# State-space layer on one core: the sequence tiles reach token order by SBUF transfers and square transposes on the vector engine

## The chip, the cores and the metric

The kernel runs on one core of a Trainium2 chip. The metric is device time in microseconds (us) of one execution; the kernel before takes 1616.34 us (median of three runs, 1615.97 to 1617.44). The engines are named as in the profile: PE is the matrix engine (PEld its weight loads), DVE the vector engine, ACT the scalar engine, POOL GpSimd, and SP the engine that issues the DMAs here.

## The reference, cut to what matters

The layer is a Mamba-2 block beside a small feed-forward branch, on two sequences of 512 tokens with 512 features. The part that the change touches is the scan over 128 heads of 64 channels:

```python
hs, Bx, Cx = jnp.split(hBC, [INTER, INTER + G * N], axis=-1)      # after conv and silu
X = (hs * dt[..., None]).reshape(b, nchunk, CH, H, P)
M = Gm * Lmat.transpose(0, 2, 3, 4, 1)
Y_diag = jnp.einsum('bclsh,bcshp->bclhp', M, X)
states = jnp.einsum('bclhn,bclhp->bchpn', B_decay, X)
Y_off = jnp.einsum('bclhn,bchpn->bclhp', Cc, prev_states) * sdo[..., None]
y = (Y_diag + Y_off).reshape(b, L, H, P) + D_res                   # D_res = D * hs
xg = scan_out * jax.nn.silu(gate)
```

The projection and the convolution leave hs with channels on the partitions and tokens along the row. The two products that contract over tokens (Y_diag and states) need X with tokens on the partitions, so each tile of hs has to be turned.

## The kernel before

Stage one normalises x, computes dt and the feed-forward branch; stage two makes B and C for eight groups; stage four is the output projection with the group norm. The change lies in **stage three**, which runs over 64 tiles t of 128 channels (two heads), each with two batches b of 512 tokens (four chunks of 128). The loop variable n of every engine's program counts rounds: in round n the engines convolve tile n, scan tile n-1 and finish tile n-2. Each engine has its own program in a fixed order, and semaphores join them. A helper `after(engine, name, u)` waits until step u = 2t + b of that name is done.

In round n the orders are:

- **PE**: `fill(n, 0, b)` for both batches (projection of hs, 24 matmuls of 512 columns), `states(n-1, b)`, `fill(n-1, 1, b)` (projection of the gate, 24 matmuls), `outputs(n-1, b)`, and then `turn_hs(n, b)`: four 128x128 transposes per batch through the identity into PSUM (L831). `states` waits for `decay` on POOL.
- **ACT**: `drop(n-1, 0)` (eight activations), `tap_next(n, 0)` (first tap, L252), `exps(n-1, 0)`, `drop(n-1, 1)`, `tap_next(n, 1)`, `first_state(n-1, b)`, `exps(n-1, 1)`, the weight split `split_hi`, `silu_hs(n, 0)` (L273), `silu_gate(n-1, b)` (L909), `silu_hs(n, 1)`, and a table load.
- **DVE**: `skip(n-2, 0)`, `skip(n-2, 1)` (L985), `scale_hs(n-1, 0)`, `scale_hs(n-1, 1)` (L953, reads the turned tile in PSUM and times dt into `xd`), `conv(n, 0)` (three taps, L260), `mix(n-1, 0)` (L962), `carry(n-1, 0)`, `carry(n-1, 1)` (L976), `mix(n-1, 1)`, `conv(n, 1)`.
- **POOL**: `decay(n-1, b)` (L1026, `xd` to `xw`), `gating(n-2, b)` (L1043, in place in `yg`), `scale_c(n-1, b)` (L1035), `split_lo` (L157).
- **SP**: `cs_for(n, 1)`, `cs_for(n, 0)` (L779, waits for the drops of the round), `store(n-2, b)` of `yg` (L784), `growth(n, b)` (L772), and `load_pair`, the weights of a later tile (L148).

The convolution, the silu and the skip term all use one tile `hs` in token order. `yg` has one buffer per batch, so `skip` waits until the store of the tile before has landed.

Of the kernel before, what the change touches and what calls it, by code (L numbers as in the profile page):

```python
# [22 lines left out]
ALU = mybir.AluOpType  # L23
# [30 lines left out]
WARM = 28  # L54

# [8 lines left out]
def layer_kernel(nc, x, w_pairs, w_dt, params, dt_bias, a_log, norm_w, w_out,  # L64
# [6 lines left out]
    with ExitStack() as top:  # L71
# [48 lines left out]
        with ExitStack() as front:  # L120
# [75 lines left out]
            hs = sb("hs", [P, 2, BATCH, SEQ])  # L196
            gate = sb("gate", [P, 2, BATCH, SEQ])
# [66 lines left out]
            def conv(dve, t, q, b):  # L264

                u = t * 2 + b
                dve.wait_ge(s["tap0"], at("tap0", u))
                taps_rest(dve, hs[:, q % 2, b], hs_bank[:, b], par_of(t), s["taps"], at("taps", u - 1))
# [97 lines left out]
            def _(act):  # L366
# [126 lines left out]
                for b in range(BATCH):  # L493
                    act.wait_ge(s["filled"], at("filled", b))
                    tap_first(act, hs[:, 0, b], hs_bank[:, b], par_of(0), s["tap0"])
# [237 lines left out]
            with ExitStack() as three:  # L733
                sb, _ = alloc(three)
                xd = sb("xd", [P, BATCH, NC, P])
# [8 lines left out]
                y_bank = [bank[:, 4 + b].rearrange("p (c l) -> p c l", l=CH) for b in range(BATCH)]  # L744
                turn_bank = [bank[:, 6 + b].rearrange("p (c l) -> p c l", l=CH) for b in range(BATCH)]
                state_bank = turn_bank
# [18 lines left out]
                def _(sp):  # L765
# [15 lines left out]
                    def store(t, b):  # L781

                        sp.wait_ge(s["gated"], at("gated", t * 2 + b))
                        sp.dma_start(gated_dram[t, :, bass.ts(b, SEQ)], yg[:, b]).then_inc(gated_stored[b], 16)  # L784

                    for b in range(BATCH):
                        cs_for(0, b)
# [23 lines left out]
                def _(pe):  # L811
# [14 lines left out]
                    def turn_hs(t, b):  # L826
                        u = t * 2 + b
                        after(pe, "hs_ready", u)
                        after(pe, "prev_steps", u - 2)
                        for c in range(NC):  # L830
                            last = pe.transpose(turn_bank[b][:, c], hs[:, t % 2, b, bass.ts(c, CH)], ident[:])  # L831
                        last.then_inc(s["hs_turned"], 1)

                    def states(t, b):
                        u = t * 2 + b
                        after(pe, "xd_ready", u)
                        after(pe, "xw_ready", u)
                        for c in range(NC - 1):
# [20 lines left out]
                    for b in range(BATCH):  # L859
                        turn_hs(0, b)  # L860
                    for n in range(1, TILES + 1):
# [11 lines left out]
                        if n < TILES:  # L873
                            for b in range(BATCH):
                                turn_hs(n, b)

                @block.scalar
                def _(act):
# [20 lines left out]
                    def tap_next(t, b):  # L899
                        u = t * 2 + b  # L900
                        after(act, "filled", u)
                        after(act, "skip_added", u - 4)
                        tap_first(act, hs[:, t % 2, b], hs_bank[:, b], par_of(t), s["tap0"])

                    def silu_gate(t, b):
                        u = t * 2 + b
                        act.wait_ge(gate_filled, u + 1)
                        after(act, "gated", u - 4)
# [38 lines left out]
                def _(dve):  # L947
                    def scale_hs(t, b):
                        u = t * 2 + b
                        after(dve, "hs_turned", u)  # L950
                        after(dve, "y_full", u - 2)
                        after(dve, "xw_ready", u - 2)
                        dve.tensor_tensor(by_head(xd[:, b]), by_head(turn_bank[b]),  # L953
# [25 lines left out]
                    def skip(t, b):  # L979
# [3 lines left out]
                        if t:  # L983
                            dve.wait_ge(gated_stored[b], t * 16)
                        dve.scalar_tensor_tensor(yg[:, b], hs[:, t % 2, b],  # L985
                                                 par[:, t, W_D:W_D + 1],
                                                 y_bank[b].rearrange("p c l -> p (c l)"),
# [13 lines left out]
                    for n in range(1, TILES + 1):  # L1001
                        if n >= 2:
                            for b in range(BATCH):
                                skip(n - 2, b)
                        for b in range(BATCH):
# [15 lines left out]
                def _(pool):  # L1021
# [17 lines left out]
                    def gating(t, b):  # L1039
# [3 lines left out]
                        pool.tensor_tensor(yg[:, b], yg[:, b], gate[:, t % 2, b], ALU.mult).then_inc(s["gated"], 1)  # L1043

                    for n in range(1, TILES + 1):
                        for b in range(BATCH):
                            decay(n - 1, b)
                        if n >= 2:
                            for b in range(BATCH):
                                gating(n - 2, b)  # L1050
# [272 lines left out]
```

## Time and profile before

| | |
|---|---|
| median of three runs | 1616.34 us |
| the profiled execution | 1616.02 us |
| its span, first to last instruction | 1614.2 us |
| PE busy | 1593.4 us, 99% of the span |
| DVE busy | 1206.4 us, 75% |
| ACT busy | 1199.6 us, 74% |
| POOL busy | 818.2 us, 51% |
| DMA queue of SP | 45.4% of 16 engines' span |

Stage three runs from 183.6 us to about 1240 us. A busy share is an average over stages; the timeline of one round shows the order in which the engines wait for each other. The durations in the timeline overlap slightly on one engine, as the next instruction starts before the last has drained; the distance from start to start is what an instruction takes of the engine.

### The profile page before, as it was taken

How to read it: one execution, taken by the hardware profiler on the slowest of the kernel's cores; microseconds unless marked ns; L12 is line 12 of the kernel's file. 1: busy time of each engine (PE TensorE's matmuls, PEld its weight loads, DVE VectorE, ACT ScalarE, POOL GpSimd, SP SyncE). 2: the span in 40 equal slices, each digit the busy share in tenths (PEclk: the TensorE clock that was granted, in tenths of full speed). 3: DMA queues.
4: the chain of work that ended last, by engine and by line, in shares of the span. 5: the costliest groups of instructions: out<-in, count | busy, mean ns of one | idle time of the engine just before them, and what ended most of it. 6: DMA issues, size and time to landing. Idle time of an engine off the chain costs nothing. (4 is left out here: it accounts for less than half of the span.)

```text
span 1614.2 us, 28676 instructions
## 1 busy us (share of the span) xinstructions
PE 1593.4 (99%) x10460; PEld 1350.7 (84%) x10460; DVE 1206.4 (75%) x2040; ACT 1199.6 (74%) x2348; POOL 818.2 (51%) x495
## 2 busy tenths in 40 slices
PE   8999999999999999999999999999997999999999
PEld 6788888888888888888888888888886888888887
DVE  6877667676776777676776767676767899988886
ACT  4675688888888888888888888888887454444442
POOL 2253377676767677676767677776765000000000
PEclk9999999999999999999999999999999999999999
DMA  3022355555464645555464645455456633443321
GB/s 127 27 91 66 115 160 185 175 167 193 154 205 147 203 155 180 181 171 189 154 206 149 202 154 188 172 170 189 156 219 224 243 127 130 156 157 110 125 105 53
DMA packets 125899, 253.43 MB, mean 157 GB/s; under 512 B 8768, under 2 KB 44736, under 8 KB 123584
## 3 DMA queue, kind: packets, MB, share of 16 engines
q1 hardware_dynamic: 125760, 251.59, 45.4%
q8 instruction: 85, 1.39, 0.3%
q14 instruction: 54, 0.44, 0.1%
HBM read 212.76 MB, written 38.80 MB: 156 GB/s over the span
## 5 line engine op out<-in xcount | busy, mean ns | idle before, releaser
L59 PE MATMUL bank<-x_hi,w_hi 128*128 128x512 f32 x1152 | 462.3, 401 | 0.0
L61 PE MATMUL bank<-x_hi,w_lo 128*128 128x512 f32 x1152 | 449.6, 390 | 0.0
L60 PE MATMUL bank<-x_lo,w_hi 128*128 128x512 f32 x1152 | 448.5, 389 | 0.0
L260 DVE SCALAR_TENSOR_TENSOR hs<-bank,par,hs 128x511 f32<-128x511 f32 (+2 forms) x384 | 287.1, 748 | 176.1 <-ACT hs L252 167.1
L885 ACT ACTIVATE em<-rows,cs_tok 128x128 f32<-128x128 f32 x1024 | 312.0, 388 | 3.8 <-DMA rows<-cs_rows 3.8
L1035 POOL TENSOR_TENSOR cg<-grow,c_ch 128x768 f32<-128x768 f32 x128 | 295.7, 2335 | 3.5 <-DMA grow<-cs_grow 3.5
L157 POOL TENSOR_TENSOR w_lo<-w_raw,w_hi 128x1024 fp32r<-128x1024 f32 x73 | 223.7, 3064 | 105.5 <-ACT w_hi L153 105.4
L61 PEld LDWEIGHTS bank<-x_hi,w_lo 128*128 128x128 f32 x1152 | 216.3, 188 | 46.3
L60 PEld LDWEIGHTS bank<-x_lo,w_hi 128*128 128x128 f32 x1152 | 217.1, 188 | 40.7 <-issue 0.5
L59 PEld LDWEIGHTS bank<-x_hi,w_hi 128*128 128x128 f32 x1152 | 217.0, 188 | 40.5 <-issue 0.5
L1026 POOL TENSOR_TENSOR xw<-xd,to_end 128x384 f32<-128x384 f32 x128 | 104.1, 835 | 258.8 <-DVE xd L953 258.8
L962 DVE TENSOR_TENSOR em<-em,cb 128x1024 f32<-128x1024 f32 x128 | 187.4, 1464 | 1.1 <-ACT em L891 1.1
L985 DVE SCALAR_TENSOR_TENSOR yg<-hs,par,bank 128x512 f32<-128x512 f32 x128 | 95.3, 747 | 117.7 <-PE bank L855 70.5
L252 ACT ACTIVATE hs<-bank,par 128x512 f32<-128x512 f32 x128 | 98.9, 773 | 112.8 <-PE bank L61 112.8
L851 PE MATMUL bank<-em,xd 128*64 128x128 f32 x2048 | 180.5, 276 | 1.8 <-POOL cg L1035 1.8
L1043 POOL TENSOR_TENSOR yg<-yg,gate 128x512 f32<-128x512 f32 x128 | 164.9, 1310 | 1.6 <-DVE yg L985 1.6
L855 PE MATMUL bank<-cg,prev 128*64 128x128 f32 x1536 | 149.3, 273 | 0.0
L1151 ACT ACTIVATE rms<-rms 128x1 f32<-128x1 f32 x64 | 13.0, 203 | 180.0 <-DVE rms L1184 180.0
L851 PEld LDWEIGHTS bank<-em,xd 128*64 128x64 f32 x2048 | 121.6, 137 | 24.6 <-issue 24.6
L891 ACT ACTIVATE em<-em 128x1024 f32<-128x1024 f32 x128 | 134.9, 1054 | 0.0
L976 DVE SCALAR_TENSOR_TENSOR prev<-prev,whole,bank 128x64 f32<-128x64 f32 x512 | 115.3, 277 | 17.4 <-ACT prev L897 12.5
L1224 DVE TENSOR_REDUCE g_red<-g_sq 128x128 f32<-128x1024 f32 x64 | 126.5, 1977 | 0.0
(167 smaller groups left out, 2729.8 us busy)
## 6 DMA issues: line engine op xcount, KB each, us to landing
rows<-cs_rows SPq DMA_DIRECT2D x128, 512.0 KB, 5.6
grow<-cs_grow SPq DMA_DIRECT2D x128, 384.0 KB, 7.1
w_raw<-w_pairs SPq DMA_DIRECT2D x73, 512.0 KB, 5.0
gated<-yg SPq DMA_DIRECT2D x128, 256.0 KB, 6.1
g_raw<-gated SPq DMA_DIRECT2D x15, 2048.0 KB, 8.1
cb<-w_out SPq DMA_DIRECT2D x16, 1024.0 KB, 7.1
cb<-x SPq DMA_DIRECT2D x4, 512.0 KB, 5.3
x_plus_ffn<-m_sb SPq DMA_DIRECT2D x8, 256.0 KB, 2.0
```

Source lines behind the costliest of these rows:

```text
L59: pe.matmul(out, a_hi, b_hi, start=first, stop=False)
L60: pe.matmul(out, a_hi, b_lo, start=False, stop=False)
L61: return pe.matmul(out, a_lo, b_hi, start=False, stop=last)
L157: pool.tensor_tensor(w_lo[:, slot], w_raw[:], w_hi[:, slot].bitcast(F32), ALU.subtract).then_inc(ring["lo"], 1)
L260: dve.scalar_tensor_tensor(dst[:, back:], bank[:, 0:SEQ - back], now[:, TAPS - 1 - back:TAPS - back], dst[:, back:], ALU.mult, ALU.add).th ...
L851: last = pe.matmul(y_bank[b][bass.ts(h, HD), c], xd[:, b, c, bass.ts(h, HD)], em[:, b, h, c], start=True, stop=c == 0)
L855: last = pe.matmul(y_bank[b][bass.ts(h, HD), c], prev[:, b, c - 1, bass.ts(h, HD)], cg[:, b, h, c - 1], start=False, stop=True)
L885: act.activation(em[:, b, h, c], rows[:, b, h, bass.ts(c, CH)], ACT.Relu, scale=-1.0, bias=cs_at(t, b, c, h)).then_inc(s[DROPS[b]], 1)
L891: act.activation(em[:, b], em[:, b], ACT.Exp, scale=-1.0).then_inc(s["exp_done"], 1)
L962: dve.tensor_tensor(em[:, b].rearrange("p h c l -> p h (c l)"), em[:, b].rearrange("p h c l -> p h (c l)"), cb[:, b, q:q + 1].rearrange("p ...
L1035: pool.tensor_tensor(cg[:, b].rearrange("p h c l -> p h (c l)"), grow[:, b], c_ch[:, t % G, b:b + 1].rearrange("p b c l -> p b (c l)").to_ ...
L1043: pool.tensor_tensor(yg[:, b], yg[:, b], gate[:, t % 2, b], ALU.mult).then_inc(s["gated"], 1)
```

## The change

Three tiles of memory replace one. The taps and their sum now go to `hs_pre`; the silu reads `hs_pre` and writes `hs` with each chunk of 128 tokens cut in four squares of 32, square number j outermost (`SQ` = 32, `SQS` = 4). When the silu of both batches of a tile is done, SP issues four SBUF-to-SBUF transfers (`spread`), one per j: square j of all 128 channels (256 values of each, both batches) goes to the 32 partitions from 32j on in `hs_rows`, four channels to a partition. DVE then turns each batch with one instruction of 32x32 transposes (`turn_hs`) into `xd`, and `scale_hs` multiplies `xd` in place by dt. PE's eight transposes per tile are gone; its `outputs` write their PSUM bank in the new token order, and `skip` reads it so.

On DVE a round now begins `skip(n-2, 0)`, `turn_hs(n-1, 0)`, `scale_hs(n-1, 0)`, `skip(n-2, 1)`, `turn_hs(n-1, 1)`, `scale_hs(n-1, 1)`. POOL takes `gating(n-2, b)` ahead of `decay(n-1, b)`, batch by batch, and writes its result, back in token order, into the tile `gate`, from which it is stored; `skip` thus no longer waits for a store. SP takes `cs_for(n, 0)` ahead of the stores, `cs_for(n, 1)` behind them, and `spread(n)` between `growth` and `load_pair`.

```diff
             def silu_hs(act, t, par_t, b):
                 u = t * 2 + b
                 act.wait_ge(s["taps"], at("taps", u))
-                act.activation(hs[:, par_t, b], hs[:, par_t, b], ACT.Silu).then_inc(s["hs_ready"], 1)
+                after(act, "skip_added", u - 4)
+                act.activation(hs_in_order(par_t, b), squares(hs_pre[:, b]), ACT.Silu).then_inc(s["hs_ready"], 1)
...
+                    def spread(t):
+
+                        after(sp, "hs_ready", 2 * t + 1)
+                        after(sp, "hs_turned", 2 * t - 1)
+                        for j in range(SQS):
+                            sp.dma_start(hs_rows[bass.ts(j, SQ)].rearrange("p i b x -> p i (b x)"),
+                                         hs[:, t % 2, j].rearrange("p b x -> p (b x)")).then_inc(hs_spread, 16)
+
+                    spread(0)
...
                         if n < TILES:
-                            for b in reversed(range(BATCH)):
-                                cs_for(n, b)
+                            cs_for(n, 0)
                         if n >= 2:
                             for b in range(BATCH):
                                 store(n - 2, b)
+                        if n < TILES:
+                            cs_for(n, 1)
...
                         if n < TILES:
                             for b in range(BATCH):
                                 growth(n, b)
+                            spread(n)
...
-                    def turn_hs(t, b):
-                        u = t * 2 + b
-                        after(pe, "hs_ready", u)
-                        after(pe, "prev_steps", u - 2)
-                        for c in range(NC):
-                            last = pe.transpose(turn_bank[b][:, c], hs[:, t % 2, b, bass.ts(c, CH)], ident[:])
-                        last.then_inc(s["hs_turned"], 1)
-
                     def states(t, b):
                         u = t * 2 + b
                         after(pe, "xd_ready", u)
                         after(pe, "xw_ready", u)
+                        after(pe, "prev_steps", u - 2)
...
+                    def turn_hs(t, b):
+                        u = t * 2 + b
+                        dve.wait_ge(hs_spread, (t + 1) * SQS * 16)
                         after(dve, "y_full", u - 2)
                         after(dve, "xw_ready", u - 2)
-                        dve.tensor_tensor(by_head(xd[:, b]), by_head(turn_bank[b]),
+                        dve.transpose(xd[:, b].rearrange("p c (q i) -> p i c q", q=SQ),
+                                      hs_rows[:, :, b].rearrange("p i (c s) -> p i c s", s=SQ)).then_inc(s["hs_turned"], 1)
+
+                    def scale_hs(t, b):
+                        u = t * 2 + b
+                        after(dve, "hs_turned", u)
+                        dve.tensor_tensor(by_head(xd[:, b]), by_head(xd[:, b]),
...
-                        if t:
-                            dve.wait_ge(gated_stored[b], t * 16)
-                        dve.scalar_tensor_tensor(yg[:, b], hs[:, t % 2, b],
+                        after(dve, "gated", u - 2)
+                        dve.scalar_tensor_tensor(yg[:, b].rearrange("p (j x) -> p j x", j=SQS), hs[:, t % 2, :, b],
...
                     for n in range(1, TILES + 1):
-                        if n >= 2:
-                            for b in range(BATCH):
+                        for b in range(BATCH):
+                            if n >= 2:
                                 skip(n - 2, b)
-                        for b in range(BATCH):
+                            turn_hs(n - 1, b)
                             scale_hs(n - 1, b)
...
-                        pool.tensor_tensor(yg[:, b], yg[:, b], gate[:, t % 2, b], ALU.mult).then_inc(s["gated"], 1)
+                        pool.tensor_tensor(squares(gate[:, t % 2, b]), yg[:, b].rearrange("p (j c s) -> p j c s", c=NC, s=SQ),
+                                           squares(gate[:, t % 2, b]), ALU.mult).then_inc(s["gated"], 1)
 
                     for n in range(1, TILES + 1):
                         for b in range(BATCH):
+                            if n >= 2:
+                                gating(n - 2, b)
                             decay(n - 1, b)
-                        if n >= 2:
-                            for b in range(BATCH):
-                                gating(n - 2, b)
```

## Rows read from the trace of the kernel before

**Rows 1.** Busy times on the page, and the granted clock in 40 slices.
```profile
PE 1593.4 (99%) x10460; PEld 1350.7 (84%) x10460; DVE 1206.4 (75%) x2040; ACT 1199.6 (74%) x2348; POOL 818.2 (51%) x495
...
PEclk9999999999999999999999999999999999999999
```

**Rows 2.** Busy time by stretch: one round, under the head of the view.
```profile
core 0: us, PE busy (x) PEld busy (x) DVE busy (x) ACT busy (x) POOL busy (x), PEclk, DMA share, GB/s
704.42:720.92 16.50, 16.50 (x128) 14.14 (x126) 11.59 (x21) 14.41 (x31) 11.89 (x8) 1.00 0.52 176
```

**Rows 3.** Timeline of PE's weight loads in one round: start, length, what.
```profile
704.39 0.19 PEld L59 LDWEIGHTS bank<-x_hi,w_hi 128*128 128x128 f32 x1
...
710.04 0.42 PEld L851 LDWEIGHTS bank<-em,xd 128*64 128x64 f32 x8 [0.35 <-issue]
...
713.25 0.86 PEld L831 LDWEIGHTS bank<-ident,hs 128*128 128x128 f32 x8 [0.17 <-issue]
714.08 0.19 PEld L59 LDWEIGHTS bank<-x_hi,w_hi 128*128 128x128 f32 x1
...
719.43 1.54 PEld L839 LDWEIGHTS bank<-xw,b_tok 128*128 128x128 f32 x12
720.89 0.19 PEld L59 LDWEIGHTS bank<-x_hi,w_hi 128*128 128x128 f32 x1
```

**Rows 4.** Timeline of DVE in the round from 713 us.
```profile
713.37 0.75 DVE L985 SCALAR_TENSOR_TENSOR yg<-hs,par,bank 128x512 f32<-128x512 f32 x1 [0.56 <-PE bank L855]
714.03 1.28 DVE L953 TENSOR_TENSOR xd<-bank,dt 128x512 f32<-128x512 f32 x2
717.95 2.31 DVE L260 SCALAR_TENSOR_TENSOR hs<-bank,par,hs 128x511 f32<-128x511 f32 x3 [2.63 <-ACT hs L252]
720.18 1.64 DVE L962 TENSOR_TENSOR em<-em,cb 128x1024 f32<-128x1024 f32 x1
722.06 1.87 DVE L976 SCALAR_TENSOR_TENSOR prev<-prev,whole,bank 128x64 f32<-128x64 f32 x8 [0.24 <-ACT prev L897]
723.85 1.22 DVE L962 TENSOR_TENSOR em<-em,cb 128x1024 f32<-128x1024 f32 x1
724.98 2.31 DVE L260 SCALAR_TENSOR_TENSOR hs<-bank,par,hs 128x511 f32<-128x511 f32 x3
```

**Rows 5.** Timeline of ACT at the end of that round.
```profile
725.93 1.31 ACT L909 ACTIVATE gate<-bank 128x512 f32<-128x512 f32 x2
727.33 0.63 ACT L273 ACTIVATE hs<-hs 128x512 f32<-128x512 f32 x1
```

**Rows 6.** Timeline of POOL in that round.
```profile
714.80 1.63 POOL L1026 TENSOR_TENSOR xw<-xd,to_end 128x384 f32<-128x384 f32 x2 [3.98 <-DVE xd L953]
716.38 2.56 POOL L1043 TENSOR_TENSOR yg<-yg,gate 128x512 f32<-128x512 f32 x2
718.89 4.64 POOL L1035 TENSOR_TENSOR cg<-grow,c_ch 128x768 f32<-128x768 f32 x2
```

**Rows 7.** Timeline of SP's issues: two stores in one row.
```profile
722.32 0.94 SPq L784 DMA_DIRECT2D gated<-yg  x2
```

**Rows 8.** DMA issues: count, KB each, median us from issue to landing.
```profile
x_plus_ffn<-m_sb SPq DMA_DIRECT2D x8, 256.0 KB, 2.0
...
cs_rows<-xn SPq DMA_DIRECT2D x1, 512.0 KB, 2.6
...
nw<-norm_w SPq DMA_DIRECT2D x1, 32.0 KB, 1.8
```

**Rows 9.** First and last start of the scaling, view of its line.
```profile
L953 DVE TENSOR_TENSOR xd<-bank,dt x128: 678/681/685, 185.5 to 1226.1; 128x512 f32<-128x512 f32 x128
```

**Rows 10.** Groups by form: a reduction reading by columns, a contiguous operation.
```profile
L1224 DVE TENSOR_REDUCE g_red<-g_sq 128x128 f32<-128x1024 f32 x64 | 126.5, 1977 | 0.0
...
L1220 DVE TENSOR_TENSOR g_lo<-g_raw,g_hi 128x1024 fp32r<-128x1024 f32 x62 | 75.5, 1218 | 1.4 <-ACT g_hi L1164 1.4
```

**Rows 11.** Waits by engine and line: total us, times, longest.
```profile
DVE yg L985 <- DMA gated<-yg: 47.2, 37, 2.1
```

More of the change, by code:

```diff
@@ L54 @@
 WARM = 28
+SQ = 32
+SQS = CH // SQ
 def mm3(pe, out, a_hi, a_lo, b_hi, b_lo, first, last):
@@ L195, in layer_kernel @@
             c_ch = sb("c_ch", [P, G, BATCH, NC - 1, CH])
-            hs = sb("hs", [P, 2, BATCH, SEQ])
-            gate = sb("gate", [P, 2, BATCH, SEQ])
+            hs = sb("hs", [P, 2, SQS, BATCH, NC * SQ])
+            hs_pre = sb("hs_pre", [P, BATCH, SEQ])
+            hs_rows = sb("hs_rows", [P, P // SQ, BATCH, NC * SQ])
             two = ExitStack()
@@ L267, in conv, with hs_in_order @@
                 dve.wait_ge(s["tap0"], at("tap0", u))
-                taps_rest(dve, hs[:, q % 2, b], hs_bank[:, b], par_of(t), s["taps"], at("taps", u - 1))
+                taps_rest(dve, hs_pre[:, b], hs_bank[:, b], par_of(t), s["taps"], at("taps", u - 1))
+            squares = lambda a: a.rearrange("p (c j s) -> p c j s", j=SQS, s=SQ)
+            def hs_in_order(par_t, b):
+                return hs[:, par_t, :, b].rearrange("p j (c s) -> p c j s", s=SQ)
             def silu_hs(act, t, par_t, b):
@@ L494, in _ @@
                     act.wait_ge(s["filled"], at("filled", b))
[L495 removed]
+                    tap_first(act, hs_pre[:, b], hs_bank[:, b], par_of(0), s["tap0"])
                 keep_b(G - 1)
@@ L734, in layer_kernel @@
                 sb, _ = alloc(three)
+                gate = sb("gate", [P, 2, BATCH, SEQ])
                 xd = sb("xd", [P, BATCH, NC, P])
@@ L743, in layer_kernel @@
                 grow_loaded = [sem(f"grow_loaded{b}") for b in range(BATCH)]
-                y_bank = [bank[:, 4 + b].rearrange("p (c l) -> p c l", l=CH) for b in range(BATCH)]
-                turn_bank = [bank[:, 6 + b].rearrange("p (c l) -> p c l", l=CH) for b in range(BATCH)]
-                state_bank = turn_bank
+                y_bank = [bank[:, 4 + b].rearrange("p (j c s) -> p c j s", c=NC, s=SQ) for b in range(BATCH)]
+                state_bank = [bank[:, 6 + b].rearrange("p (c l) -> p c l", l=CH) for b in range(BATCH)]
+                hs_spread = sem("hs_spread")
                 head = lambda a, t: a[:, :, bass.ds(t * 2, 2)].rearrange("p c (h o) -> p c h o", o=1)
@@ L901, in tap_next @@
                         after(act, "filled", u)
-                        after(act, "skip_added", u - 4)
-                        tap_first(act, hs[:, t % 2, b], hs_bank[:, b], par_of(t), s["tap0"])
+                        after(act, "hs_ready", u - 2)
+                        tap_first(act, hs_pre[:, b], hs_bank[:, b], par_of(t), s["tap0"])
                     def silu_gate(t, b):
@@ L907, in silu_gate @@
                         act.wait_ge(gate_filled, u + 1)
-                        after(act, "gated", u - 4)
+                        if t >= 2:
+                            act.wait_ge(gated_stored[b], (t - 1) * 16)
                         act.activation(gate[:, t % 2, b], gate_bank[:, b], ACT.Silu).then_inc(s["gate_ready"], 1)
@@ L947, in _ @@
                 def _(dve):
+                    def turn_hs(t, b):
+                        u = t * 2 + b
+                        dve.wait_ge(hs_spread, (t + 1) * SQS * 16)
+                        after(dve, "y_full", u - 2)
+                        after(dve, "xw_ready", u - 2)
+                        dve.transpose(xd[:, b].rearrange("p c (q i) -> p i c q", q=SQ),
+                                      hs_rows[:, :, b].rearrange("p i (c s) -> p i c s", s=SQ)).then_inc(s["hs_turned"], 1)
                     def scale_hs(t, b):
@@ L1042, in gating @@
                         after(pool, "gate_ready", u)
-                        pool.tensor_tensor(yg[:, b], yg[:, b], gate[:, t % 2, b], ALU.mult).then_inc(s["gated"], 1)
+                        pool.tensor_tensor(squares(gate[:, t % 2, b]), yg[:, b].rearrange("p (j c s) -> p c j s", c=NC, s=SQ),
+                                           squares(gate[:, t % 2, b]), ALU.mult).then_inc(s["gated"], 1)
                     for n in range(1, TILES + 1):
                         for b in range(BATCH):
+                            if n >= 2:
+                                gating(n - 2, b)
                             decay(n - 1, b)
-                        if n >= 2:
-                            for b in range(BATCH):
-                                gating(n - 2, b)
                         for b in range(BATCH):
```

10 lines of the change are left out of this document (2 added, 8 removed).

## The prediction

> **What bounds the kernel now.** I read the busy times and the granted clock first: PE is busy for 99% of the span at the full clock [rows 1]. A busy PE need not be the limit, so I then read one round of stage three: PE 16.50 us of 16.50, ACT 14.41, POOL 11.89, DVE 11.59 [rows 2]. The first and last start of the scaling give the mean round: (1226.1 - 185.5 - 0.6) / 63 = 16.51 us, the 0.6 being the distance of the two batches [rows 4, 9]. In PE's timeline one kind of work follows the other with gaps of 0.17 and 0.35 us [rows 3]. The other engines wait for PE: DVE stands 2.63 us for the first tap, which waits for the fill [rows 4], POOL 3.98 us for the scaled tile [rows 6]. So PE's list of work sets the round, and what leaves that list is worth its length, until another loop is longer. A sum of busy times shows no such loop; it takes the waits in their order.
>
> **What leaves PE.** The eight transposes start at 713.25 and the next fill's weights at 714.08 [rows 3]: 0.83 us of a round. With nothing else in the way the round is 16.51 - 0.83 = 15.68 us.
>
> **What the change adds, and the loop that it closes.** Before, the turn of tile n stands at the end of PE's round and needs only the silu of that tile, which ended 1.8 us ahead (727.96 less a round is 711.45 [rows 5], against 713.25 [rows 3]). After, the turn passes through SP, the DMA queue and DVE, and DVE's first work of the round (turn, scaling) waits for the last work of its own round before (the taps of batch 1) by way of ACT and the four transfers. DVE is in order: behind the turn stand the scaling, the second skip, the taps of batch 0, the mix, the carry, the mix and the taps of batch 1, and everybody else waits for one of these. Nothing overlaps the transfers on DVE but `skip(n-2, 0)` (0.75 us). I follow the loop from the moment T at which the transfers have landed, by distances from start to start:
>
> - turn of batch 0: no row shows it. The nearest contiguous operation of that size is the scaling, 0.68 us [rows 9]; I take 0.70, since the scaling behind it waits for its end.
> - scaling 0.60 (714.03 to 714.63, half of the pair less its overlap), second skip 0.66 (713.37 to 714.03), second turn 0.70, second scaling 0.60 [rows 4]: with the first turn 3.26 us.
> - taps of batch 0: 717.95 to 720.18, 2.23. Mix of batch 0: 1.64 (without the 0.24 of waiting behind it). Carry: 722.06 to 723.85, 1.79. Mix of batch 1: 1.13. Taps of batch 1: 2.31 [rows 4]. Together 9.10.
> - silu of batch 1: the taps end at 727.29, the silu at 727.96 [rows 4, 5]: 0.67.
>
> That is 3.26 + 9.10 + 0.67 = 13.03 us. The second scaling now has both inputs in SBUF and runs beside the gating on POOL. The mix shows what such company costs: 1.64 us where `scale_c` ran beside it (POOL from 718.89 to 723.5) against 1.22 where it did not [rows 4, 6], 0.42 for 1024 elements, so 0.2 for 512. I add it: 13.23.
>
> **The transfers.** From the end of the silu SP needs about 0.03 us, then issues four. A pair of issues takes 0.94 us, so one follows another after 0.48 [rows 7]: the last starts 1.44 us later. No row is an SBUF-to-SBUF transfer. The nearest are 32 KB in 1.8 us, 256 KB from SBUF in 2.0, 512 KB in 2.6 [rows 8]. From the last two, 256 KB cost 0.6 us and the fixed part is 1.4, so a lone 128 KB would take 1.7: lower end 0.03 + 1.44 + 1.7 = 3.17. If the four run at half that rate one behind the other, since each lands on only 32 partitions: 0.03 + 1.4 + 4 x 0.6 = 3.83, the upper end. I take 3.5, the middle, which is also the last issue with the row of 256 KB. Below 1.4 us of fixed time nothing in the rows speaks for.
>
> On the width of the target the Trainium skill has a rule that speaks against this change (SBUF — State Buffer, section "Door 1: The DMA port swizzle"): partitions 0 to 31 reach 8 of the 16 ports, and a transfer onto them was measured at 189 GB/s where 128 partitions gave 328. By that rule the wait is near the 3.83 above and the time 1653 us. No row here shows a transfer onto few partitions.
>
> **The sum.** Round = 13.23 + 3.5 = 16.73 us, longer than PE's 15.68 and 0.22 longer than now. Over 63 rounds +13.9 us. At the start of stage three the first tile's transfers begin at about 184.0 and land 3.5 us later, where the scaling now starts at 185.54 [rows 9]: +1.9. The last round has the same tail. 1616.02 (the profiled execution's own time, 0.3 under the median, so no correction) + 15.8 = 1631.8: **1632 us**.
>
> **What is costed at nothing, and its cover.** The second loop runs through POOL, PE and ACT: from T, decay 0 ends at 2.2, the second gating (1.28 [rows 6]) at 3.5 and decay 1 at 4.3; then states of batch 1 (half of 719.43 to 720.89, 0.73), the gate's fills (704.39 to 710.04, 5.65) [rows 3], half of 1.31 for its silu and 0.63 for the silu of hs [rows 5]: 12.0 with the hops, against 13.2 on DVE. So about 1 us covers a slower gating (its new order of elements), the silu's new order of writing and the moved gating; beyond that they count in full. PE has 5.35 us of fills (714.08 to 719.43) before the states and will wait for batch 1 about 1 us a round. `load_pair` now stands behind the transfers, some 2.5 us later; its split comes 11 us after it. `cs_for(n, 1)` stands behind the stores, which by then are 1 us past their gating; `growth` is issued 9 us after T at the latest, so its data are through before the transfers start. The four transfers add 512 KB to a round at a DMA share of 0.52 [rows 2]. The wait of the skip for a store, 47.2 us in all [rows 11], goes; it lay in DVE's slack and gives nothing. PSUM written in blocks of 32 tokens: nothing.
>
> **The rivals.**
> (a) **The wait is short and the round ends faster.** The transfers land at the lower end, 3.17, and the scaling meets no contention: 13.03 + 3.17 = 16.20 us, 63 x -0.31 + 1.9 = -17.6: 1598 us, and 1585 if a transfer inside SBUF lands 0.2 us sooner still. For it: no transfer goes to DRAM, where all rows of stores end. Against: 512 KB in small pieces on 32 partitions each. The break-even is a wait of 3.3 us.
> (b) **PE still sets the round:** 63 x -0.83 = -52.3, 1564 us. It needs the whole wait in 15.68 - 13.23 = 2.45 us, less than the issues and the fixed part of a landing together (1.44 + 1.4). Little speaks for it.
> (c) **The turn itself is slow, and the kernel is clearly slower.** It writes `xd` with a step of four elements. The only DVE operation with a long step, the reduction that reads by columns, takes 1977 ns for 1024 elements where a contiguous one takes 1218 [rows 10]: a factor of 1.62. With it a turn is 1.14 instead of 0.70, two of them +0.88: round 17.61, 63 x 1.10 + 1.9 = +71: 1687 us. It decides from a turn of about 0.9 us on. Against: that row's step is 512 bytes, this one's 16.
> The Trainium skill (SBUF — State Buffer, the same section) says that accesses that cross to a new 16-byte line each pay a penalty, and each write of the turn does. That is the mechanism of (c); the trace has the reduction's 1977 ns, and nothing at 16 bytes.
> (d) **Even:** between (a) and the forecast, a round within 0.05 us of 16.51.
>
> **How the numbers follow.** Forecast (the chain through DVE with a wait of 3.4 to 3.9 and a plain turn, 1620 to 1660): 0.38, of which about 0.15 for transfers at half rate. (a) 0.29. (b) 0.05. (c) 0.17. (d) 0.11. Faster 0.34, same 0.11, slower 0.55; a difference of 0.2%, 3 us, is about the least that a measurement of this kernel can tell from none. Both signs hold much of the chance, so the range for 8 in 10 must reach over (a) and to (c): 1583 to 1692. It leaves out (b) and the far end of (c). The forecast's own range is 1620 to 1660.
>
> **What would show it.** In the after trace: no L831 on PE; PE waits about 1 us a round ahead of the states of batch 1, for `xw` on POOL; DVE waits about 3.4 us a round at the turn of batch 0 (0.67 + 3.5 - 0.75), released by the DMA into `hs_rows`, and not at L260 for the first tap; the turn takes 0.70 us; the taps of batch 1 end straight before the silu of batch 1; SP's four issues lie 0.48 us apart, and the last lands 3.5 us after that silu. If PE shows no waits, (b) holds and the loop is wrong. If the turn takes over 0.9 us, (c). If the wait at the turn is over 4 us and the turn is short, transfers at half rate or queued behind others are the cause. If POOL's gating takes over 2 us, the second loop binds and the sum is off by that.

## The result, and the profile after

The changed kernel takes 1971.66 us (median of four runs, 1970.76 to 1973.02) against 1616.24 for the kernel before (with a fourth run of it, so not quite the 1616.34 given above): a ratio of 1.220, 95% interval 1.218 to 1.222. It was forecast slower, at 1632 us with 1692 as the upper bound: the sign is right, the size is far off, and the time lies outside the range. The profiled execution has a span of 1969.1 us.

The page after: busy times and the granted clock, to be read against [rows 1].

```profile
PE 1696.4 (86%) x9948; PEld 1394.3 (71%) x9948; DVE 1483.7 (75%) x2168; ACT 1214.1 (62%) x2348; POOL 767.4 (39%) x495
...
PEclk9999888888988888888888988889888979999999
```

PE is busy for 103 us more than before although the transposes left it, and its clock is no longer full. The mean round, from the first and last start of the scaling, is (1580.3 - 190.5 - 2.4) / 63 = 22.02 us instead of 16.51. One round of DVE, against [rows 4]:

```profile
805.69 1.09 DVE L964 STREAM_TRANSPOSE xd<-hs_rows 128x512 f32<-128x512 f32 x1 [5.68 <-DMA hs_rows<-hs]
806.82 0.69 DVE L970 TENSOR_TENSOR xd<-xd,dt 128x512 f32<-128x512 f32 x1
807.43 0.74 DVE L1001 SCALAR_TENSOR_TENSOR yg<-hs,par,bank 128x512 f32<-128x512 f32 x1
808.09 1.10 DVE L964 STREAM_TRANSPOSE xd<-hs_rows 128x512 f32<-128x512 f32 x1
809.22 0.97 DVE L970 TENSOR_TENSOR xd<-xd,dt 128x512 f32<-128x512 f32 x1
810.12 2.30 DVE L263 SCALAR_TENSOR_TENSOR hs_pre<-bank,par,hs_pre 128x511 f32<-128x511 f32 x3
812.34 1.63 DVE L979 TENSOR_TENSOR em<-em,cb 128x1024 f32<-128x1024 f32 x1
813.89 1.86 DVE L993 SCALAR_TENSOR_TENSOR prev<-prev,whole,bank 128x64 f32<-128x64 f32 x8
815.67 3.42 DVE L979 TENSOR_TENSOR em<-em,cb 128x1024 f32<-128x1024 f32 x1
819.01 2.31 DVE L263 SCALAR_TENSOR_TENSOR hs_pre<-bank,par,hs_pre 128x511 f32<-128x511 f32 x3
822.15 0.75 DVE L1001 SCALAR_TENSOR_TENSOR yg<-hs,par,bank 128x512 f32<-128x512 f32 x1 [0.83 <-PE bank L870]
827.62 1.11 DVE L964 STREAM_TRANSPOSE xd<-hs_rows 128x512 f32<-128x512 f32 x1 [4.73 <-DMA hs_rows<-hs]
```

From one turn of batch 0 to the next 21.93 us pass. From the turn to the taps of batch 1 DVE waits for nothing; 0.83 us at the skip lie beside the transfers, and the turn then waits 4.73 us for the DMA into `hs_rows` (5.68 a round earlier). So the loop is the forecast one. Besides the longer wait, two things in it are not as forecast: the turn takes 1.10 us, and the second mix (815.67) takes 3.42 us where the first takes 1.63. POOL in the same stretch, against [rows 6]:

```profile
807.59 0.83 POOL L1042 TENSOR_TENSOR xw<-xd,to_end 128x384 f32<-128x384 f32 x1 [6.22 <-DVE xd L970]
808.38 1.27 POOL L1059 TENSOR_TENSOR gate<-yg,gate 128x512 f32<-128x512 f32 x1
810.27 0.83 POOL L1042 TENSOR_TENSOR xw<-xd,to_end 128x384 f32<-128x384 f32 x1 [0.63 <-DVE xd L970]
811.06 4.60 POOL L1051 TENSOR_TENSOR cg<-grow,c_ch 128x768 f32<-128x768 f32 x2
815.61 2.39 POOL L159 TENSOR_TENSOR w_lo<-w_raw,w_hi 128x1024 fp32r<-128x1024 f32 x1
```

The weight split on POOL begins at 815.61, 0.06 us ahead of the second mix, and ends at 818.00; the mix ends 1.09 us later, a little less than the 1.22 us that the second mix takes in [rows 4]. In the kernel before, [rows 6] merge the two `scale_c` of a round; the view of their line, of the two rounds from 702.4 to 720.7, tells them apart (ns, shortest, median and longest):

```profile
L1035 POOL TENSOR_TENSOR cg<-grow,c_ch x4: 1844/2338/2848, 702.4 to 720.7; 128x768 f32<-128x768 f32 x4
```

The first of a round takes 1.84 us and the second, from 720.7 on, 2.8. The first ends at 720.73, and the mix that began at 720.18 ends at 721.82, again 1.09 us later. ACT's timeline has the silus, against [rows 5]:

```profile
820.46 0.60 ACT L920 ACTIVATE gate<-bank 128x512 f32<-128x512 f32 x1 [2.13 <-PE bank L63]
821.35 0.63 ACT L283 ACTIVATE hs<-hs_pre 128x512 f32<-128x512 f32 x1 [0.29 <-DVE hs_pre L263]
```

And SP's queue has the four issues, against [rows 7]:

```profile
822.00 2.49 SPq L802 DMA_DIRECT2D hs_rows<-hs  x4
```

The silu of batch 1 ends at 821.98 and the turn begins at 827.62: the transfers take 5.64 us of the round. The issues stand 0.62 us apart, not 0.48. What SP issues next, `load_pair` with 512 KB at 824.53, starts while they are under way; no run leaves it out, so its part in the 5.64 us is open. On the page the transfers land late too (KB each, us from issue to landing):

```profile
hs_rows<-hs SPq DMA_DIRECT2D x256, 128.0 KB, 3.4
```

### The profile page after: what moved, and what is told of

It reads as the page before. It is cut to its first block and busy times, and to the rows that moved or that the text cites. A ratio compares the mean times of both kernels' runs of the same rounds, so it can differ in the third digit from the quotient of the medians.

```text
span 1969.1 us, 28099 instructions
## 1 busy us (share of the span) xinstructions
PE 1696.4 (86%) x9948; PEld 1394.3 (71%) x9948; DVE 1483.7 (75%) x2168; ACT 1214.1 (62%) x2348; POOL 767.4 (39%) x495
## 5 line engine op out<-in xcount | busy, mean ns | idle before, releaser
L61 PE MATMUL bank<-x_hi,w_hi 128*128 128x512 f32 x1152 | 506.6, 440 | 2.3 <-PEq L740 2.3
L964 DVE STREAM_TRANSPOSE xd<-hs_rows 128x512 f32<-128x512 f32 x128 | 141.0, 1101 | 348.9 <-DMA hs_rows<-hs 348.9
L854 PE MATMUL bank<-xw,b_tok 128*128 128x128 f32 x768 | 158.0, 359 | 253.2 <-DVE xd L970 159.8
L854 PEld LDWEIGHTS bank<-xw,b_tok 128*128 128x128 f32 x768 | 130.0, 250 | 290.0 <-DVE xd L970 283.5
L979 DVE TENSOR_TENSOR em<-em,cb 128x1024 f32<-128x1024 f32 x128 | 319.9, 2499 | 0.0
L263 DVE SCALAR_TENSOR_TENSOR hs_pre<-bank,par,hs_pre 128x511 f32<-128x511 f32 (+2 forms) x384 | 285.8, 744 | 12.6 <-ACT hs_pre L255 3.5
L1059 POOL TENSOR_TENSOR gate<-yg,gate 128x512 f32<-128x512 f32 x128 | 163.9, 1280 | 274.3 <-DVE yg L1001 274.3
L159 POOL TENSOR_TENSOR w_lo<-w_raw,w_hi 128x1024 fp32r<-128x1024 f32 x73 | 176.2, 2414 | 69.3 <-ACT w_hi L155 69.3
L907 ACT ACTIVATE prev<-bank 128x128 f32<-128x128 f32 x128 | 35.5, 278 | 236.7 <-PE bank L854 236.4
L920 ACT ACTIVATE gate<-bank 128x512 f32<-128x512 f32 x128 | 76.0, 595 | 131.5 <-PE bank L63 131.1
```

Source lines behind the costliest of these rows:

```text
L61: pe.matmul(out, a_hi, b_hi, start=first, stop=False)
L159: pool.tensor_tensor(w_lo[:, slot], w_raw[:], w_hi[:, slot].bitcast(F32), ALU.subtract).then_inc(ring["lo"], 1)
L263: dve.scalar_tensor_tensor(dst[:, back:], bank[:, 0:SEQ - back], now[:, TAPS - 1 - back:TAPS - back], dst[:, back:], ALU.mult, ALU.add).th ...
L854: last = pe.matmul(state_bank[b][:, c], b_tok[:, b, c, t % G], xw[:, b, c], start=True, stop=True)
L979: dve.tensor_tensor(em[:, b].rearrange("p h c l -> p h (c l)"), em[:, b].rearrange("p h c l -> p h (c l)"), cb[:, b, q:q + 1].rearrange("p ...
L1059: pool.tensor_tensor(squares(gate[:, t % 2, b]), yg[:, b].rearrange("p (j c s) -> p c j s", c=NC, s=SQ), squares(gate[:, t % 2, b]), ALU.m ...
```

## The experiments

Where nothing else is said, an experiment is an edit of the changed kernel, and its round is the mean of 63, reckoned from the scaling's first and last start as above. A single time stands against 1614 to 1616 us for the kernel before.

### The transfers left out

```diff
-                            spread(n)
...
-                        dve.wait_ge(hs_spread, (t + 1) * SQS * 16)
+                        dve.wait_ge(hs_spread, SQS * 16)
```

> The changed kernel without its transfers after the first tile: the vector engine turns the same rows of hs_rows every round, so the scan works on wrong data, and nothing waits for a DMA. Theory A (the loop through DVE and the transfers sets the round of 21.95 us): DVE alone has 16.3 us of work from one turn to the next in the profile after (4.43 turn, scaling and skip, 2.22, 1.55, 1.78, 3.34 for the second mix, 2.30, and 0.66 for the first skip), so the round falls to 16.3 us if the second mix stays at 3.4 us, or to PE's 15.7 if it goes back to 1.2: 1615 or 1577 us. PE's granted clock is back at 1.0. Theory B (only the wait for the DMA is new; the turns and the mix cost nothing): 1564 us with DVE waiting for PE as before the change.

Measured: 1571.06 us, 43 us under the kernel before, with a round of 15.72 us. The view by stretch has PE busy throughout at full clock (columns as in [rows 2]):

```profile
400.00:1000.00 600.00, 600.00 (x4429) 508.53 (x4428) 539.16 (x841) 550.45 (x1149) 457.41 (x268) 1.00 0.58 185
```

In DVE's timeline the second mix is short:

```profile
812.64 1.22 DVE L978 TENSOR_TENSOR em<-em,cb 128x1024 f32<-128x1024 f32 x1
```

So turns, scalings in SBUF and the new order cost nothing by themselves while nothing waits for a DMA; they become costs because the loop over the transfers puts them on the path. Both theories allowed a time near this one, so the time does not choose between them; that DVE would stay at 16.3 us is refuted: the 3.4 us of the mix belong to the place at which it falls, not to the operation.

### POOL's weight split behind the second mix

```diff
                         if n < TILES:
+                            after(pool, "m_ready", (n - 1) * 2 + 1)
                             split_lo(pool, n + 1 + G, (n + 1) % 2)
```

> POOL begins the subtraction of the weight split only when DVE's second mix is done. Theory A1 (DVE's operation with two SBUF inputs stands still until POOL's operation that began 0.06 us earlier has ended): the second mix goes from 3.4 us back to 1.2, the round falls by 2.2 us to 19.8 as long as DVE's loop binds, 1832 us; if the chain over PE at its lower clock and the gate's silu is next (it ends 0.25 us ahead of the taps in the slower rounds), less, 1860 to 1950 us. Theory A2 (the second mix is slow for another reason, the DMA traffic or its operands): the mix stays at 3.4 us and the time at 1971 us.

Measured: 1882.76 us, in the second band of A1, with a round of 20.65. The second mix is 1.22 us again, which settles A1 against A2. But the round fell by 1.37 us and not by 2.2. The taps of batch 1 now end about 820.4, and the silu behind them starts only at 821.04, as the gate's silu stands ahead of it in ACT's order and waits for PE. In DVE's timeline of this kernel the mix stands at its own length, and DVE now waits for PE at the first skip:

```profile
816.99 1.22 DVE L979 TENSOR_TENSOR em<-em,cb 128x1024 f32<-128x1024 f32 x1
...
822.24 0.75 DVE L1001 SCALAR_TENSOR_TENSOR yg<-hs,par,bank 128x512 f32<-128x512 f32 x1 [1.80 <-PE bank L870]
```

ACT's timeline has the gate's silu and its wait:

```profile
820.55 0.60 ACT L920 ACTIVATE gate<-bank 128x512 f32<-128x512 f32 x1 [2.13 <-PE bank L63]
```

### The same transfers onto all 128 partitions

```diff
-                            sp.dma_start(hs_rows[bass.ts(j, SQ)].rearrange("p i b x -> p i (b x)"),
+                            sp.dma_start(hs_rows[:, j].rearrange("p b x -> p (b x)"),
```

> The same four transfers of 128 KB with pieces of 1 KB, but each onto the 128 partitions that it comes from, so hs_rows is in the wrong order and the output too. Theory P (few partitions make the transfers slow): the last transfer lands about 1 us sooner and the round falls by that, 1905 to 1920 us. Theory Q (the four issues of 0.62 us, the first byte and the receipt make the 5.6 us): within 0.1 us a round, 1965 to 1975 us.

Measured: 1868.07 us, a round of 20.43. The landing went from 3.4 to 2.1 us for the same bytes in the same pieces, and from the silu's end (816.82, with SP's first issue at 816.84) to the turn at 820.79 it is 3.97 us instead of 5.64. The page's DMA issues, then DVE's timeline at the turn:

```profile
hs_rows<-hs SPq DMA_DIRECT2D x256, 128.0 KB, 2.1
```

The turn:

```profile
820.79 1.12 DVE L964 STREAM_TRANSPOSE xd<-hs_rows 128x512 f32<-128x512 f32 x1 [3.98 <-DMA hs_rows<-hs]
```

Theory P holds, and with 1.67 us in the rounds shown (1.59 in the mean round) the width of the target is worth more than it said.

### PE kept busy

```diff
+                        after(pe, "prev_steps", u - 2)
+                        for _ in range(6 + b):
+                            pe.matmul(state_bank[b][:, NC - 1], ident[:], tri[:], start=True, stop=True)
                         after(pe, "xd_ready", u)
                         after(pe, "xw_ready", u)
-                        after(pe, "prev_steps", u - 2)
```

> PE runs six and seven small matmuls (ident by tri, into an unused quarter of the state bank) before it waits for the scaled tile of batch 0 and 1. Theory A (DVE's loop sets the round, PE's clock costs nothing): the granted clock of stage three goes from 0.89 to near 1.0 and the time stays within 1%, 1955 to 1990 us. Theory C (the lower clock of PE is what costs, as the page shows 103 us more of PE busy time in spite of the transposes that left): the time falls by 80 us or more.

Measured: 1973.87 us at a granted clock of 0.96 in the stretch from 400 to 1000 us, against 0.89, and a round of 22.08. The lower clock of PE costs the changed kernel nothing.

### Late weight split and a busy PE together

Both edits just shown, in one kernel.

> The late weight split and PE's filler matmuls together. In the run with the late split alone the round fell by 1.5 us and not 2.2, to 20.3, and the silu of batch 1 waited 2.1 us for PE's gate fills, which took 7.2 us at a clock of 0.92. Theory C2 (once the mix is short, the chain over PE binds, through its lower clock): with the clock kept up those fills take 5.7 us, DVE's loop binds again, the round is 19.8 us, 1825 to 1845 us. Theory E (POOL's later weight split or something else holds the second chain): no gain over the late split alone, 1875 to 1890 us.

Measured: 1839.22 us, a round of 19.95, at a full clock in the view by stretch:

```profile
400.00:1000.00 600.00, 574.93 (x4271) 492.04 (x4272) 419.29 (x663) 440.13 (x903) 334.93 (x211) 1.00 0.59 172
```

With PE kept busy the late split is worth 2.13 us a round (22.08 to 19.95), without it 1.37. So C2: the clock costs nothing while DVE's loop is longer, and 0.7 us a round, 44 us in all, once that loop is shorter.

### The turn written without a step

```diff
-                        dve.transpose(xd[:, b].rearrange("p c (q i) -> p i c q", q=SQ),
+                        dve.transpose(xd[:, b].rearrange("p c (i q) -> p i c q", q=SQ),
```

> The turn writes its 32 values next to each other instead of four elements apart, so the channels of xd are in the wrong order and the output too. Theory S (the step of 16 bytes makes the turn 1.10 us where 0.70 was forecast): the turn takes 0.7 us and the round falls by 0.8, 1920 us. Theory T (a turn of 512 elements takes 1.10 us in any order): 1.1 us and 1965 to 1975 us.

Measured: 1946.23 us. The turn is 0.71 us, as Theory S has it, but the round fell by 0.39 us and not by 0.8, so the time lies between the two theories. The second scaling took half of what the turns gave: it now meets the gating of POOL earlier and takes 1.37 us instead of 0.97. DVE's timeline has the turn and the second scaling:

```profile
816.64 0.71 DVE L964 STREAM_TRANSPOSE xd<-hs_rows 128x512 f32<-128x512 f32 x1 [5.66 <-DMA hs_rows<-hs]
...
819.39 1.37 DVE L970 TENSOR_TENSOR xd<-xd,dt 128x512 f32<-128x512 f32 x1
```

### The four transfers in another order

```diff
-                        for j in range(SQS):
+                        for j in (0, 2, 1, 3):
```

> The same four transfers in the order of squares 0, 2, 1, 3, so that one after another goes to the lower and the upper 64 partitions. Theory P2 (two transfers in a row onto the same half of the partitions share its ports): landings shorter, the wait at the turn falls by 0.3 to 1 us, 1910 to 1955 us. Theory P3 (each transfer is slow by itself on its 32 partitions, whatever comes before it): within 0.15 us a round, 1962 to 1980 us.

Measured: 1973.64 us, the round 22.07, the landing 3.4 us as before. The order makes no difference (P3).

### One transfer in place of four

```diff
-                        for j in range(SQS):
-                            sp.dma_start(hs_rows[bass.ts(j, SQ)].rearrange("p i b x -> p i (b x)"),
-                                         hs[:, t % 2, j].rearrange("p b x -> p (b x)")).then_inc(hs_spread, 16)
+                        sp.dma_start(hs_rows[:].rearrange("p i b x -> p (i b x)"),
+                                     hs[:, t % 2].rearrange("p j b x -> p (j b x)")).then_inc(hs_spread, 16)
```

> In the changed kernel one transfer of 512 KB, each partition to itself in pieces of 4 KB, takes the place of the four; hs_rows is in the wrong order and the output too. With four transfers the time from the end of the silu to the turn was 5.64 us, with four onto all partitions 3.97. If the issues are the rest of it (four at 0.62 us, so the last goes out 1.9 us late), one transfer takes 2.6 to 2.9 us as the row of 512 KB before, the round falls to 19.0 to 19.3 us, 1785 to 1805 us. If the bytes are the rest, 3.5 to 4 us and 1850 to 1870 us.

Measured: 1820.48 us, a round of 19.71. The issue stands at 812.47, straight behind the silu, and the turn at 815.72: 3.27 us, between the two expectations. SP's queue has the one issue:

```profile
812.47 0.47 SPq L801 DMA_DIRECT2D hs_rows<-hs  x1
```

DVE's timeline has the turn behind it:

```profile
815.72 1.10 DVE L963 STREAM_TRANSPOSE xd<-hs_rows 128x512 f32<-128x512 f32 x1 [2.65 <-DMA hs_rows<-hs]
```

The 5.64 us are thus 3.27 for one wide transfer, 0.70 for making it four, and 1.67 for 32 partitions each; the mean rounds of the three kernels (22.02, 20.43, 19.71) lie 1.59 and 0.72 us apart.

### Taps and silus ahead of the mixes

```diff
                         if n < TILES:
                             conv(dve, n, n, 0)
+                            conv(dve, n, n, 1)
                         mix(n - 1, 0)
                         for b in range(BATCH):
                             carry(n - 1, b)
                         mix(n - 1, 1)
-                        if n < TILES:
-                            conv(dve, n, n, 1)
```

On ACT the order becomes exps, weight split, silu of hs for both batches, first states, gate silus; on SP the transfers stand ahead of `growth`.

> The taps and the silu of both batches of tile n come before the mix and the carry of tile n-1 on DVE and before the first states and the gate's silus on ACT, and SP issues the four transfers ahead of growth. Theory A (the loop turn, ..., taps of batch 1, silu, transfers sets the round): mix, carry and mix (6.7 us in the profile after) leave that loop and run while the transfers do. It is then 5.64 + 8.95 (turns, scalings, second skip, both taps) + 0.67 = 15.3 us, PE's 15.7 binds or nearly, and DVE's own list is about 15: a round of 15.7 to 16.5 us, 1565 to 1620 us, with PE's clock back at 1.0. Theory D (the transfers and the work they add are too much in any order; 16.3 us of DVE work with the blocked mix): a round over 17 us, above 1650 us.

Measured: 1713.53 us, ratio 1.061 (1.059 to 1.063), a round of 17.98. DVE's wait for the DMA fell from about 5 us to 1.06, so the loop over the transfers is what the order removes. But the forecast for it missed by 1.5 us a round, and the time lies in the band of theory D (above 1650 us), so this run alone does not refute D. What its trace shows is POOL in DVE's way again, now at the first mix. DVE's timeline has the first mix:

```profile
809.36 3.19 DVE L979 TENSOR_TENSOR em<-em,cb 128x1024 f32<-128x1024 f32 x1
```

POOL's has the weight split begun just ahead of it:

```profile
809.06 2.40 POOL L159 TENSOR_TENSOR w_lo<-w_raw,w_hi 128x1024 fp32r<-128x1024 f32 x1 [0.76 <-ACT w_hi L155]
```

PE's weight loads have the wait that this gives:

```profile
813.51 0.45 PEld L866 LDWEIGHTS bank<-em,xd 128*64 128x64 f32 x8 [2.10 <-DVE em L979]
```

The mix begins 0.30 us behind POOL's weight split, ends 1.09 us after it, and PE waits 2.10 us for it.

### The weight split between the mixes, and behind both

```diff
+                            after(pool, "m_ready", (n - 1) * 2 + 0)
                             split_lo(pool, n + 1 + G, (n + 1) % 2)
```

> Taps first, as in the run before, and POOL begins the subtraction of the weight split only when the mix of batch 0 is done. In that run the first mix took 3.19 us beside the subtraction that began 0.30 us ahead of it, and PE stood 2.10 us ahead of the outputs waiting for it. Theory A1 (a DVE operation with two SBUF inputs stands still until POOL's running operation ends, and that held the round at 17.9): the first mix takes 1.2 us, the second up to 1.9 (the rest of the subtraction), PE's wait at the outputs of batch 0 goes, the round is 16.0 to 16.6 us, 1592 to 1630 us. Theory F (the wait for the transfers, 1.1 us, and the silu's place hold the round): no more than 0.3 us a round, above 1690 us.

> The same, with POOL's subtraction behind the second mix. Both mixes should take 1.2 us, so DVE's list is 0.7 us shorter than with the split between; against that the subtraction then ends about when PE wants the split weights for the next fill. Theory A1: 15.7 to 16.3 us a round if PE does not wait for the weights, 1565 to 1610 us; with that wait, 16.3 to 17.0, 1610 to 1655 us. Theory F: above 1690 us.

Both edits are made on the version with the taps first; the second has + 1 for + 0. Between: 1664.07 us, ratio 1.030 (1.029 to 1.032), round 17.18. Behind both: 1709.82 us, ratio 1.058 (1.057 to 1.060), round 17.90, with PE waiting 0.94 us for the split weights ahead of the fill. The mixes take 1.22 us in either, as A1 has it, but both times miss its bands: 1664.07 lies between A1's and F's, and 1709.82 in F's. The traces point to a loop over ACT that the expectations left out. In the version with the split between, ACT waits for PE at the first tap, and the carry on DVE waits for ACT's first state. ACT's timeline:

```profile
808.96 0.78 ACT L255 ACTIVATE hs_pre<-bank,par 128x512 f32<-128x512 f32 x1 [2.42 <-PE bank L63]
```

DVE's timeline:

```profile
818.25 1.87 DVE L993 SCALAR_TENSOR_TENSOR prev<-prev,whole,bank 128x64 f32<-128x64 f32 x8 [1.08 <-ACT prev L907]
```

### ACT in a new order

```diff
-                        for b in range(BATCH):
-                            drop(n - 1, b)
-                            if n < TILES:
-                                tap_next(n, b)
-                            if b == 0:
-                                exps(n - 1, 0)
+                        drop(n - 1, 0)
+                        exps(n - 1, 0)
+                        drop(n - 1, 1)
+                        if n < TILES:
+                            tap_next(n, 0)
                         exps(n - 1, 1)
+                        if n < TILES:
+                            tap_next(n, 1)
+                        for b in range(BATCH):
+                            first_state(n - 1, b)
```

> The version with the taps first and the weight split between the mixes, and on ACT both drops before the first tap (which waited 2.42 us for PE), and the first states ahead of the weight split and the silus (the carry waited 1.08 us for them). In that version a loop over ACT held the round at 17.1 us: first tap, one drop, two exps, the other first tap, the weight split, the table and both silus, 9.1 us, then first state, carry, mix, outputs, fill. Theory G (that loop is what is left; the transfers, 5.7 us, are covered): PE's own 15.7 us plus a few tenths at the outputs of batch 1, a round of 15.8 to 16.2, 1570 to 1600 us, faster than the kernel before. Theory H (the loop over the transfers binds as soon as ACT is quicker): 5.7 + 9.0 + 0.7 = 15.4 plus what the silus wait, above 16.5 us a round, 1616 us or more.

The edit is made on the version with the taps first and the split between the mixes. Measured: 1603.22 us against 1614.85, ratio 0.993 (0.992 to 0.995). This is the one version with all its transfers that is faster than the kernel before, by 0.7%. PE's weight loads show a round of 16.04 us (803.63 to 819.67; the mean is (1213.3 - 189.2 - 2.4) / 63 = 16.22), with 0.39 us left at the outputs of batch 1, for the second mix:

```profile
803.63 0.19 PEld L61 LDWEIGHTS bank<-x_hi,w_hi 128*128 128x128 f32 x1 [0.17 <-issue]
...
817.99 0.42 PEld L866 LDWEIGHTS bank<-em,xd 128*64 128x64 f32 x8 [0.39 <-DVE em L980]
...
819.67 0.19 PEld L61 LDWEIGHTS bank<-x_hi,w_hi 128*128 128x128 f32 x1 [0.17 <-issue]
```

It is 3 us beyond the band expected of theory G, and under that of H; it also rules out D, that the transfers are too much in any order. The transfers are covered but for a wait of 1.48 us on DVE, which PE does not feel.

## Why the prediction was wrong, point by point

- **PE sets the round before; 0.83 us of it are the transposes.** Right. With nothing waiting for transfers the round is 15.72 us, forecast 15.68.
- **The loop from the turn over taps, silu and transfers takes PE's place.** Right, and the cause of the loss: without the transfers 1571 us, with the taps and silus taken ahead of the mixes 1714, both against 1972. PE waits ahead of the states for POOL's `xw`, DVE at the turn, as said; but PE's waits are 2.80 us for batch 0 and 1.94 for batch 1, where about 1 us for batch 1 was forecast. (The profile puts these waits down to DVE's scaling; but PE starts at 808.49 and 811.18, straight behind the ends of `xw` on POOL, 808.42 and 811.10.)
- **The length of the loop, 16.73 us.** This step failed; it is 21.93 in the round shown. Three terms of the sum are off:
  - **"Mix of batch 1: 1.13."** It is 3.34 from start to start, +2.21. The number was taken from a round in which that mix ran ahead of POOL's weight split. I had seen that company on POOL costs, but turned it into a rate (0.42 us for 1024 elements) and charged it to the scaling alone. It is a wait for the whole of POOL's instruction: the price is about what is left of that when DVE's arrives. In [rows 4] the first mix began at 720.18 beside the `scale_c` shown above, of which 0.55 us were left; it ended 1.09 us after that one, as the second mix does behind the weight split after the change. So its 0.42 us were the rest of an instruction and not a rate. I should have laid POOL's list beside DVE's at the new times; the weight split (POOL, 2.4 us) then falls on the second mix. The Trainium skill (SBUF — State Buffer, section "Who interferes with whom") has the rule: a DVE instruction with two SBUF inputs contends with a GpSimd instruction that reads SBUF, over a pair of ports that is an exclusive lock. The trace agrees: 3.42 us beside a split begun 0.06 us earlier, 1.22 when it is made to wait.
  - **"I take 3.5" for the transfers**, ends 3.17 and 3.83. It is 5.64, +2.14. Four issues cost 0.62 us each and not the 0.48 of a pair of stores, and one wide transfer from SBUF to SBUF already takes 3.27 from silu to turn, with a landing of 3.2 on the page, above the 2.6 of 512 KB to DRAM [rows 8]. The price of 32 partitions, put in only as the upper end, is real: 3.97 to 5.64 us. But that upper end, 3.83, is below even the 3.97 of four transfers onto all partitions. So the port rule that the prediction takes from the Trainium skill (SBUF — State Buffer, section "Door 1: The DMA port swizzle") agrees with the trace in kind (landings of 3.4 against 2.1 us), while the wait of 3.83 and the 1653 us put beside it were too small in this term itself, by 1.81 us a round, as well as in the others.
  - **"Turn of batch 0 ... I take 0.70."** It is 1.10, 1.13 with the wait of the scaling behind it: two turns, +0.86. The step of the writes, the mechanism of rival (c), is what makes it long: 0.71 without the step. But (c) would give 1687 us, and taking the step away gave back only 25 us. The row of the reduction gave 1.14, nearer than the nearest row by kind of operation. The second scaling cost 0.90, charged 0.80: +0.1.
  - Together, with -0.09 at the first mix: 5.2 us a round, 328 us over 63 rounds, of the 340 by which the forecast was short.
- **"About 1 us covers" the second loop, over POOL, PE and ACT.** Too much: in the round shown the gate's silu ends at 821.06 and the taps at 821.32. Part of it is PE's clock, which no step of the prediction has. It cost nothing here (1973.87 us with PE kept busy), but it took about a third of what the late weight split gives once PE is kept busy.
- **The added wait's break-even, 3.3 us.** The rival that it belonged to, (a), needed a landing of 1.7 us; the fastest form tried, one wide transfer, takes 3.27 from silu to turn. Even with that the kernel is at 1820 us, as the mix and the turns are in the loop.
- **The range.** Its upper end was the forecast plus one thing going wrong. Three terms went the same way at once, and two of them further than any rival priced them: none had the second mix slow, or the transfers above 3.83 us.

## What to carry to other kernels

When a transfer comes to stand between the last and the first work of an in-order engine's round, draw the new loop and then move work out of it before anything else: the same transfers, with what came with them, cost 355 us with the old order of DVE, and the kernel is 12 us faster than before (1603 against 1615) with taps and silus first, the weight split behind the first mix and ACT's drops first. When operations are shifted in time, set the lists of DVE and POOL beside each other at the new times: here an operation on DVE with two SBUF inputs stood until POOL's had ended. In this kernel the landing of a transfer onto 32 partitions was 1.6 times that onto 128 (3.4 against 2.1 us), and a turn written with a step of 16 bytes took 1.55 times the plain one (1.10 against 0.71).

## What the runs showed of the hardware

A DVE operation with two SBUF inputs and POOL's operations on SBUF exclude each other for whole instructions, in both directions: before, POOL's weight split, begun behind the mix, took 3.16 us where it takes 2.39 alone. The turns and the taps, with one SBUF input each, take as long beside a working POOL (1.10 and 2.30 us) as without it (1.09 and 2.31). Granted clock: in the changed kernel PE stood idle for 2.80 and then 1.94 us ahead of the states, and in the stretches from 810 us on the clock falls to the lower of its two levels (0.50, that is 1.2 GHz) and is back at 1.00 from 818 us. PE's weight loads:

```profile
808.49 0.75 PEld L854 LDWEIGHTS bank<-xw,b_tok 128*128 128x128 f32 x6 [2.80 <-DVE xd L970]
811.18 1.36 PEld L854 LDWEIGHTS bank<-xw,b_tok 128*128 128x128 f32 x6 [1.94 <-DVE xd L970]
```

The view by stretch behind them, columns as in [rows 2]:

```profile
810.00:812.00 2.00, 0.79 (x4) 0.82 (x5) 1.93 (x4) 0.00 (x0) 1.73 (x2) 0.61 0.76 232
812.00:814.00 2.00, 2.00 (x8) 1.71 (x8) 2.00 (x3) 1.14 (x3) 2.00 (x2) 0.50 0.46 161
814.00:816.00 2.00, 2.00 (x6) 1.56 (x5) 1.93 (x9) 1.98 (x3) 2.00 (x2) 0.50 0.58 194
816.00:818.00 2.00, 2.00 (x8) 1.56 (x7) 2.00 (x1) 1.24 (x3) 2.00 (x1) 0.69 0.45 146
818.00:820.00 2.00, 2.00 (x10) 1.68 (x9) 1.96 (x3) 0.33 (x1) 0.00 (x1) 1.00 0.17 61
```

In the next round, with 1.53 and 1.95 us of waiting, it stayed at 1.00. What decides between the two was not tried.
